# A group-normalised 3x3 convolution with the TensorE array as four 64x64 tiles, the residual added by VectorE in place

## The edit

- Matmuls have 64 rows and 64 columns and address four tiles of the array in turn. Each tile holds one image (or half image) and seven output rows; upper and lower halves are two runs of nine taps that add up in one PSUM bank. A group is 28 rows of two images in four banks; there are two sets of banks.
- The tiles of the diagonal leave their result at the partitions of their input (home), the other two at the opposite ones (away). VectorE adds the home banks to x in one instruction of 128 partitions and 784 elements and the away banks in two of 64 partitions and 784, in place in xbuf; obuf is gone, xbuf has eight slots.
- ScalarE writes the upper halves for all 128 partitions straight from x, and the normalised float32; GpSimd subtracts all lower halves, on 128 partitions, in chunks of 29 and 27 rows for most pairs. VectorE has no subtraction left but the first chunk's.
- The first three images and the last are units of their own, an image's two half images on the two halves of the partitions, with a row more at the cut. For these the statistics of the halves are exchanged by two copies.
- The coefficients of a unit are one unbroken chain on VectorE, with the statistics of channel neighbours swapped ahead of the aggregation. The weights' signs are made on GpSimd; the TensorE warm-up is 32 matmuls over four tiles instead of 50 over two, ahead of the wait for the weights. The first unit's loads and that of the weights are issued by SyncE and ScalarE together.

```diff
-XRING = 4
-ORING = 4
-TRING = 2
 NRING = 2
-WARM_UP = 25
+XRING = 8
+HRING = 3
+WARM_UP = 8
+HEAD, TAIL = 3, 1
...
+    units = ([Unit(True, i) for i in range(HEAD)]
+             + [Unit(False, i) for i in range(HEAD, B - TAIL, 2)]
+             + [Unit(True, i) for i in range(B - TAIL, B)])
...
+    def chunks(k):
+        if units[k].split:
+            return [(0, 16), (16, 30)]
+        if k <= HEAD:
+            return [(0, 15), (15, 29), (29, 43), (43, 56)]
+        return [(0, 29), (29, 56)]
...
+    def stat_blocks(k):
+        if units[k].split:
+            return [(0 if n < 2 else 1, W + n * BN, W + (n + 1) * BN) for n in range(4)]
+        return [(0 if n < 4 else 1, n * 448, (n + 1) * 448) for n in range(7)]
...
+            def lo(k, c):
+                a, b = chunks(k)[c]
+                if k < EARLY and c == 0:
+                    pool.wait_ge(xnorm_early, k + 1)
+                else:
+                    pool.wait_ge(xnorm_ready, xnorm_before(k, c) + 1)
+                pool.wait_ge(hi_ready, chunks_before(k) + c + 1)
+                nc.gpsimd.tensor_tensor(at(halves[:, k % HRING, 1, :], a, b), at(xnorm[:, k % NRING, :], a, b),
+                                        at(halves[:, k % HRING, 0, :], a, b), ALU.subtract).then_inc(lo_ready, 1)
+            for k in range(NU):
+                for c in range(len(chunks(k))):
+                    if (k, c) != (0, 0):
+                        lo(k, c)
...
-            def lo_b(pair, slot, some, first=False):
-                a, b = chunks(first)[some[0]][0], chunks(first)[some[-1]][1]
-                dve.wait_ge(hi_ready, chunks_done(pair, some[-1], first))
-                if first and some[0] == 0:
-                    dve.wait_ge(lo_a_first, 1)
-                else:
-                    dve.wait_ge(lo_a_ready, lo_a_done(pair, some[-1], first))
-                nc.vector.tensor_tensor(half_rows(1, slot, LOW, a, b), rows(xnorm[HIGH, slot, :], a, b),
-                                        half_rows(1, slot, HIGH, a, b), ALU.subtract).then_inc(lo_b_ready, len(some))
-            def evacuate(pair, s, g):
-                b0, n = GR[g][0], len(GR[g])
-                dve.wait_ge(conv_done, pair * NB + b0 + n)
-                x_part = xbuf[:, s, b0 * BN:(b0 + n) * BN].rearrange("p (n m) -> p n m", m=BN)
-                out_part = obuf[:, s, b0 * BN:(b0 + n) * BN].rearrange("p (n m) -> p n m", m=BN)
-                nc.vector.scalar_tensor_tensor(out_part, psum[:, b0:b0 + n, 0:BN], 1.0 / SCALE, x_part,
-                                               ALU.mult, ALU.add).then_inc(evacuated, 1)
...
+            def hi(k, c):
+                a, b = chunks(k)[c]
+                s = k % XRING
+                nc.scalar.activation(at(halves[:, k % HRING, 0, :], a, b), at(xbuf[:, s, :], a, b), ACT.Identity,
                                      bias=coef[:, s, 1:2], scale=coef[:, s, 0:1]).then_inc(hi_ready, 1)
...
+            w_copy()
             deviation(0)
...
+            for k in range(NU):
+                act.wait_ge(coef_ready, 2 * (k + 1))
+                if k == 0:
+                    act.wait_ge(pads_ready, 2 * HEAD)
+                if k >= HRING:
+                    act.wait_ge(conv_done, 2 * first_group[k - HRING + 1])
+                if k >= NRING:
+                    act.wait_ge(lo_ready, chunks_before(k - NRING + 1) - 1)
+                for c in range(len(chunks(k))):
+                    if c == 0:
+                        hi(k, c)
+                        if k >= EARLY:
+                            normalise(k, c)
+                    else:
+                        normalise(k, c)
+                        hi(k, c)
+                if k + 1 < NU:
+                    deviation(k + 1)
...
+            def gather(k):
+                n = len(stat_blocks(k))
+                st = stats[:, k % 2]
+                dve.wait_ge(blocks_ready, blocks_before(k + 1))
+                nc.vector.stream_shuffle(st[:, n:2 * n, :], st[:, 0:n, :], [i ^ 1 for i in range(32)]).then_inc(coef_step, 1)
+                if units[k].split:
+                    dve.wait_ge(coef_step, steps_before(k) + 1)
+                    nc.vector.tensor_copy(stats[LOW, k % 2, 8:16, :], stats[HIGH, k % 2, 0:8, :]).then_inc(coef_step, 1)
+                    nc.vector.tensor_copy(stats[HIGH, k % 2, 8:16, :], stats[LOW, k % 2, 0:8, :]).then_inc(coef_step, 1)
+            def aggregate(k):
+                n = 16 if units[k].split else 14
+                dve.wait_ge(coef_step, steps_before(k + 1) - 3)
+                nc.vector.bn_aggr(own[:], stats[:, k % 2, 0:n]).then_inc(var_ready, 1)
+                dve.wait_ge(var_ready, k + 1)
+                nc.vector.tensor_scalar(var[:], own[:, 1:2], QUARTER, EPS * QUARTER,
                                         ALU.mult, ALU.add).then_inc(coef_step, 1)
...
+            def scale(k):
+                s = k % XRING
+                dve.wait_ge(std_ready, k + 1)
                 nc.vector.reciprocal(inv[:], std[:]).then_inc(coef_step, 1)
...
+                dve.wait_ge(coef_step, steps_before(k + 1) - 1)
                 nc.vector.tensor_scalar(dev[:], var[:], inv[:], std[:], ALU.mult, ALU.add).then_inc(coef_step, 1)
...
+                dve.wait_ge(coef_step, steps_before(k + 1))
                 nc.vector.reciprocal(coef[:, s, 0:1], dev[:]).then_inc(coef_ready, 1)
...
+                dve.wait_ge(coef_ready, 2 * k + 1)
+                nc.vector.tensor_scalar(coef[:, s, 1:2], own[:, 0:1], -1.0, coef[:, s, 0:1],
+                                        ALU.mult, ALU.mult).then_inc(coef_ready, 1)
...
+            def add_home(k, i):
+                e = first_group[k] + i
+                bank = 2 * (e % 2)
+                dve.wait_ge(conv_done, 2 * (e + 1))
+                rows = blocks_of(k, i, False)
+                nc.vector.scalar_tensor_tensor(rows, psum[:, bank:bank + 2, 0:BN], 1.0 / SCALE, rows,
+                                               ALU.mult, ALU.add).then_inc(home_done, 1)
+            def add_away(k, i):
+                e = first_group[k] + i
+                bank = 4 + 2 * (e % 2)
+                rows = blocks_of(k, i, True)
+                for here, there in ((LOW, HIGH), (HIGH, LOW)):
+                    nc.vector.scalar_tensor_tensor(rows[here], psum[there, bank:bank + 2, 0:BN], 1.0 / SCALE, rows[here],
+                                                   ALU.mult, ALU.add).then_inc(away_done, 1)
...
+            unit_stats(0, range(4))
+            coefficients(0)
+            early_normalise(0)
+            unit_stats(1, range(1))
+            early_lo()
+            unit_stats(1, range(1, 4))
+            coefficients(1)
+            early_normalise(1)
+            for k, u in enumerate(units):
+                if k >= 1:
+                    add_home(k - 1, units[k - 1].parts - 1)
+                    add_away(k - 1, units[k - 1].parts - 1)
+                if k + 2 < NU:
+                    unit_stats(k + 2, range(len(stat_blocks(k + 2))))
+                if not u.split:
+                    add_home(k, 0)
+                    add_away(k, 0)
+                if k + 2 < NU:
+                    coefficients(k + 2)
+            for j in range(2):
+                add_phase(NU - 1, j)
...
+            pe.wait_ge(filler_ready, 1)
+            for _ in range(WARM_UP):
+                for n, (lanes, cols) in enumerate(((LOW, LOW), (HIGH, HIGH), (LOW, HIGH), (HIGH, LOW))):
+                    pe.matmul(psum[cols, 3 + 4 * (n // 2), 0:448], filler[lanes, 0:CO], filler[lanes, :], start=True, stop=True)
...
+            def convolve(k, i, j):
+                u = units[k]
+                e = first_group[k] + i
+                bank = 2 * (e % 2) + j
+                start = u.top + 28 * i + 14 * j
+                c = chunk_of(k, min(start + 14, 29 if u.split else H - 1))
+                tiles = [(LOW, LOW, start, bank), (HIGH, HIGH, start, bank),
+                         (LOW, HIGH, start + BR, 4 + bank), (HIGH, LOW, start + BR, 4 + bank)]
+                for half in range(2):
+                    if half == 0:
+                        pe.wait_ge(hi_ready, chunks_before(k) + c + 1)
+                        if j == 0 and e >= 2:
+                            pe.wait_ge(home_done, homes_before(e - 1))
+                            pe.wait_ge(away_done, away_before(e - 1))
+                    elif (k, c) == (0, 0):
+                        pe.wait_ge(lo_early, 1)
+                    else:
+                        pe.wait_ge(lo_ready, chunks_before(k) + c)
+                    for n, t in enumerate(ORDER):
                         dy, dx = t // KW - 1, t % KW - 1
-                        a, b = max(n * BR, -dy), min((n + 1) * BR, H - dy)
                         left, right = max(0, -dx), min(W, W - dx)
-                        for img, cols in enumerate((LOW, HIGH)):
-                            outs = psum[cols, n, 0:BN].rearrange("p (h w) -> p h w", w=W)
```

(179 more changed lines are left out.)

326 lines of the change are left out of this document (70 added, 256 removed).

## The computation

```python
def reference(x, L0_conv_W):                 # x (32, 64, 56, 56) float32, W (64, 64, 3, 3)
    def _L0_conv_ref(x, W):
        cw = jnp.clip(W, -1.0, 1.0)
        bw = cw + jax.lax.stop_gradient(jnp.sign(W) - cw)        # the sign of W
        return jax.lax.conv_general_dilated(x, bw, window_strides=(1, 1), padding=((1, 1), (1, 1)),
                                            dimension_numbers=('NCHW', 'OIHW', 'NCHW'))
    def _gn(v, G=32, eps=1e-05):                                 # groups of two channels
        g = v.reshape(B_, G, C_ // G, H_, W_)
        m = jnp.mean(g, axis=(2, 3, 4), keepdims=True)
        s = jnp.var(g, axis=(2, 3, 4), keepdims=True)
        return ((g - m) / jnp.sqrt(s + eps)).reshape(v.shape)
    return x + _L0_conv_ref(_gn(x), L0_conv_W)
```

## The kernel as it stood

| | before |
|---|---|
| device time, median of 3 | 254.74 us |
| profiled execution, span | 253.0 us |
| TensorE matmuls busy | 207.7 us (82%) |
| VectorE busy | 235.4 us (93%) |
| ScalarE busy | 170.1 us (67%) |
| GpSimd busy | 123.8 us (49%) |
| DMA queue 1, share of 16 engines' span | 63.1% |

### Its profile

The page is one execution under the profiler, slowest core; times in us unless marked ns, Lnnn a source line. Parts: engine busy times, 40 slices in busy tenths (PEclk is TensorE's granted clock), DMA queues, the critical chain, the costliest instruction groups (busy, mean ns, idle before and its releaser), DMA issues.

```text
span 253.0 us, 5764 instructions
## 1 busy us (share of the span) xinstructions
PE 207.7 (82%) x2084; PEld 121.8 (48%) x2084; DVE 235.4 (93%) x455; ACT 170.1 (67%) x209; POOL 123.8 (49%) x74
## 2 busy tenths in 40 slices
PE   1959779798888979888897988889798887979895
PEld 0436446454544545454454545445454544547562
DVE  4899999999999999999999999999999999998793
ACT  2195868849395784939579493967939396795910
POOL 0058786808356380835638083562807356281820
PEclk9999999999999999999999999999999999999999
DMA  6990009588584957848495784859578494405148
GB/s 209 398 418 17 0 9 291 213 230 267 123 288 139 279 203 210 284 110 275 155 285 206 203 281 113 252 182 288 204 197 285 108 286 192 202 0 214 41 192 316
DMA packets 10025, 51.64 MB, mean 204 GB/s; under 512 B 1120, under 2 KB 1632, under 8 KB 10016
## 3 DMA queue, kind: packets, MB, share of 16 engines
q1 hardware_dynamic: 10016, 51.53, 63.1%
HBM read 25.84 MB, written 25.69 MB: 204 GB/s over the span
## 4 chain that ended last, share of the span: by engine, by line
issue 46%; POOL 34%; DVE 10%; PE 5%; DMA 2%; SPq 1%; POOLq 1%; ACT 0%; DVEq 0%
POOL halves L228 34%; PE psum L631 5%; DVE halves L451 3%; DVE stats L365 3%; DMA xbuf<-in_x_dram 2%; DVE xnorm L429 1%; POOL halves L238 1%; DVE obuf L460 1%; SPq L163 1%; POOLq L227 0%; DVE own L380 0%; DVE halves L438 0%; POOLq L249 0%; SPq L160 0%; DVE dev L414 0%
## 5 line engine op out<-in xcount | busy, mean ns | idle before, releaser
L631 PE MATMUL psum<-halves,w_taps 128*64 128x440 f16 (+3 forms) x2016 | 200.0, 352 | 36.0 <-DVE halves L451 19.1
L631 PEld LDWEIGHTS psum<-halves,w_taps 128*64 128x64 f16 x2016 | 117.7, 110 | 118.3 <-issue 27.4
L228 POOL TENSOR_TENSOR halves<-xnorm,halves 64x784 f16<-64x784 f32 (+2 forms) x64 | 116.2, 1817 | 115.4 <-ACT halves L269 98.9
L263 ACT ACTIVATE xnorm<-xbuf,coef 128x784 f32<-128x784 f32 (+1 forms) x59 | 59.9, 1037 | 53.4 <-DVE coef L422 53.0
L451 DVE TENSOR_TENSOR halves<-xnorm,halves 64x784 f16<-64x784 f32 (+2 forms) x61 | 82.4, 1353 | 4.5 <-POOL halves L228 2.7
L365 DVE BATCH_NORM_STATS2 stats<-xbuf 128x6 f32<-128x448 f32 x112 | 65.6, 614 | 0.5 <-DMA xbuf<-in_x_dram 0.4
L460 DVE SCALAR_TENSOR_TENSOR obuf<-psum,xbuf 128x896 f32<-128x896 f32 x64 | 61.2, 963 | 3.7 <-PE psum L631 1.9
L269 ACT CAST halves<-xnorm 128x784 f16<-128x784 f32 (+1 forms) x59 | 49.2, 834 | 0.4
L274 ACT CAST halves<-xnorm 64x784 f16<-64x784 f32 (+1 forms) x59 | 48.4, 843 | 1.1
L259 ACT ACTIVATE std<-var,zero 128x1 f32<-128x1 f32 x16 | 4.7, 295 | 8.9 <-DVE var L403 8.6
L238 POOL TENSOR_TENSOR halves<-xnorm,halves 64x784 f16<-64x784 f32 (+2 forms) x4 | 7.0, 1754 | 1.8 <-DVE halves L451 1.6
(11 more groups left out here) (23 smaller groups left out, 25.0 us busy)
## 6 DMA issues: line engine op xcount, KB each, us to landing
xbuf<-in_x_dram SPq DMA_DIRECT2D x15, 896.0 KB, 5.9
out_dram<-obuf SPq DMA_DIRECT2D x15, 896.0 KB, 7.5
xbuf<-in_x_dram SPq DMA_DIRECT2D x15, 672.0 KB, 6.9
out_dram<-obuf SPq DMA_DIRECT2D x15, 672.0 KB, 7.9
out_dram<-obuf SPq DMA_DIRECT2D x3, 448.0 KB, 3.2
xbuf<-in_x_dram SPq DMA_DIRECT2D x2, 448.0 KB, 4.1
xbuf<-in_x_dram SPq DMA_DIRECT2D x3, 224.0 KB, 5.4
out_dram<-obuf SPq DMA_DIRECT2D x1, 224.0 KB, 2.0
```

Source lines behind the costliest of these rows:

```text
L228: nc.gpsimd.tensor_tensor(half_rows(0, slot, LOW, a, b), rows(xnorm[LOW, slot, :], a, b), half_rows(1, slot, LOW, a, b), ALU.subtract).the ...
L263: nc.scalar.activation(xnorm[:, slot, a * W:b * W], xbuf[:, s, a * W:b * W], ACT.Identity, bias=coef[:, s, 1:2], scale=coef[:, s, 0:1]).th ...
L631: mm = pe.matmul(outs[:, a - n * BR:b - n * BR, left:right], w_taps[:, t, :], half_rows(img, slot, ALL, a + dy, b + dy)[:, :, left + dx:ri ...
```

## Expected

VectorE, busy 93% of the span, was taken to bound the old kernel, and TensorE the changed one: 13.5 us to the first convolution, 202 of matmuls, 5 of stalls, about 5 for the end, 226 us; range 217 to 240.

## On the chip

The kernel now needs 11.4% less time.

The kernel takes 225.82 us, the median of 4 runs (225.73 to 225.85), against 254.73 us before: a ratio of 0.886, 95% interval 0.8845 to 0.8878. The profiled span is 224.1 us.

The account below looks back on a forecast made before the run.

Parts of the forecast that it names:

- VectorE's load per pair: VectorE's work per image pair after the change: about 12.3 us, against some 14.5 before.
- The additions: VectorE's evacuations of PSUM: 0.96 us each at 784 elements, 5.8 us per image pair against 3.9.
- The unbroken chain of coefficients: VectorE's coefficients per image pair, now one unbroken chain: about 2.2 us.
- Seven statistics in a row: VectorE's statistics per image pair: 7 x 614 ns = 4.3 us.
- TensorE becoming the bound: TensorE takes over the bound from VectorE: 72 quads, 12.6 us per pair, against about 12.3 us on VectorE.
- The milder danger: Milder form of the four tiles not running together on TensorE: quads of 210 ns, giving 265 us in all.
- The size of that bound: TensorE's matmul time: about 175 ns per quad, 12.6 us per pair, 202 us for sixteen pairs.
- The columns: TensorE's column time at 2.4 GHz: 163 ns for four tiles of 392, 187 ns for a couple of 448.
- the surplus over the columns: Time per TensorE quad beyond its columns: the same 10 to 19 ns as with two tiles.
- The start: First convolution begins at about 13.5 us instead of 15.76, through a single image with half the statistics.
- The stalls: TensorE's stalls in the first units and at hand-overs, with VectorE nearly as loaded: 5 us.
- the end: Last addition and store: about 5 us, against 3 us after the last addition began before.

## Looking back

### Why the time came out where it was predicted, and which steps were off

The prediction was that VectorE, freed of its subtraction of the second image's lower halves, would stop holding up TensorE, and that the kernel would take 226 us; it took 225.8, against 254.7 before.

**The main cause is shown.** In the kernel before, VectorE was busy for 93% of the span, and TensorE stood idle for 36 us ahead of its convolution matmuls. With VectorE's subtraction of the second image's lower halves cut from 8 to 14 rows at a time to one, and nothing else changed, the old kernel took 224.9 us, with two tiles as before. With that subtraction put back on VectorE in the changed kernel, it took 311.6 us, in spite of four tiles. What brought the 29 us is the subtraction taken off VectorE, its own work and its waiting for GpSimd together: 27.7 us of them are TensorE's idle time between matmuls, which fell from 34.2 to 6.5 us. The four tiles are the means: both images' upper and lower halves stay on their own partitions, so one GpSimd subtraction covers 128 partitions, and 784 elements take 1.68 us there, where on 64 they took 1.67 (with VectorE's subtraction cut) to 1.83 us (in the kernel before).

**VectorE's load per pair** was forecast at 12.3 us and came out at 11.7. The additions were right: 0.96 us for 784 elements, six per pair, was an estimate from 896 and 448 elements, and 0.96 to 0.97 was measured. The unbroken chain of coefficients took 2.1 us (2.2 forecast). Seven statistics in a row took 3.8 us, not 7 x 614 ns = 4.3, as neighbours overlap. From one pair to the next (start us, duration us):

```profile
110.15 3.78 DVE L320 BATCH_NORM_STATS2 stats<-xbuf 128x6 f32<-128x448 f32 x7
...
121.83 3.79 DVE L320 BATCH_NORM_STATS2 stats<-xbuf 128x6 f32<-128x448 f32 x7
```

TensorE takes 11.8 us for a pair (72 quads of 164 ns), so the two are within 2% of each other. Beside that, VectorE with the 12.3 us that were forecast would have stayed the bound.

**TensorE becoming the bound** was right: from about 59 us on it was busy without a gap. The milder danger that was named, quads slowed to 210 ns, did not come: a quad (one matmul of some 329 ns on each tile) begins every 164 ns, so all four tiles run together. The Trainium skill, in "TensorEngine Tiling (Array Packing)", section "Key Properties", has it that different tiles can load weights and multiply in parallel. This trace agrees, with 4,608 matmuls, each with its own weight load, in 193.2 us.

**The size of that bound was the first miss**: 175 ns per quad were forecast, 202 us in all; measured were 164 ns in the steady part and 193.2 us. Two terms were off. The columns were taken as 392 per matmul, and 448 before; by the counts of each form they average 383 and 437, as six of nine taps have 385 (440 before) and blocks at an image's edge a row less. So a quad's columns take 160 ns, not 163. The larger miss is the surplus over the columns, taken as 10 to 19 ns from 90 matmuls that took 9.28 us. That stretch belongs to the first pair, which is still being produced while it is multiplied, and its weight loads show two waits of 0.5 us inside it (start us, duration us, [idle before]):

```profile
20.54 1.50 PEld L631 LDWEIGHTS psum<-halves,w_taps 128*64 128x64 f16 x18 [0.74 <-ACT halves L283]
...
22.57 3.20 PEld L631 LDWEIGHTS psum<-halves,w_taps 128*64 128x64 f16 x36 [0.54 <-ACT halves L274]
...
26.28 3.18 PEld L631 LDWEIGHTS psum<-halves,w_taps 128*64 128x64 f16 x36 [0.51 <-issue]
```

Behind these waits two couples began 0.53 and 0.49 us after the one before, the others some 0.19, which alone is 14 of the 206 ns per couple. In the old kernel with the subtraction cut, a whole pair of 126 matmuls took 12.02 us without a gap. Its couples began 187 ns apart on average where the columns take 182, and the convolution took 193.3 us of TensorE's time instead of 200.0. So outside the hand-overs the surplus is 4 to 5 ns with two tiles and with four, and both come to 193 us.

**The start was the second miss**: 13.5 us were forecast for the first convolution, and it began at 18.7, later than the 15.8 before. The forecast counted the smaller first image and half the statistics, and overlooked the weights. Their load was now issued on ScalarE behind two loads of the first image and landed at 8.4 us; three operations on GpSimd took 5.7 us, and the first square root stood on ScalarE behind the copies of the weights, so VectorE waited 6.35 us for it. With that load issued first, the convolution began at 13.9 us and the kernel took 221.6 us.

**The two misses cancelled**: 5.2 us too little at the start and 8.8 too much in the matmuls. The stalls (5 us forecast, 6.5 measured) and the end (5 forecast, 5.6 measured) were close. The sum also left out the 1.7 us by which the device time exceeds the profiled span. The direction is confirmed, and so is the mechanism, that VectorE's subtraction held TensorE up; the closeness of 226 to 225.8 owes something to chance. Not settled is how much the single images at the head and the end are worth, since no run changed them alone.

### What to carry to other kernels

When one engine is full and the next one waits for it, ask first whether the work can be laid out so that an operation disappears from the full engine; here the layout made a half-filled engine do twice the partitions in the same time. A surplus per matmul should be read from a stretch in which nothing is waited for, and one way to find such a stretch is to shrink the suspected producer and look again. After a change of layout, follow the first instruction's chain to each of its inputs: a small load of weights issued behind two others cost 4.3 us.

### What the runs showed of the hardware

In these runs a VectorE subtraction with both inputs in SBUF stood still while GpSimd was at one of its own. In the old kernel with VectorE's subtraction cut to one row, 56 elements took 0.21 us with GpSimd idle and up to 1.7 us beside it, ending with GpSimd's instruction. In the changed kernel with the second image's subtraction put back on VectorE, 1624 elements took 4.66 us, of which about 3 us ran beside GpSimd, while 1512 took 1.72 us with GpSimd idle. GpSimd waited for VectorE as well. These are subtractions of one pair in the old kernel:

```profile
118.27 1.93 DVE L451 TENSOR_TENSOR halves<-xnorm,halves 64x784 f16<-64x784 f32 x1
...
120.36 4.04 POOL L228 TENSOR_TENSOR halves<-xnorm,halves 64x784 f16<-64x784 f32 x2 [1.00 <-ACT halves L269]
...
121.44 1.43 DVE L451 TENSOR_TENSOR halves<-xnorm,halves 64x784 f16<-64x784 f32 x1
...
125.50 0.97 DVE L451 TENSOR_TENSOR halves<-xnorm,halves 64x784 f16<-64x784 f32 x1
...
126.70 0.97 DVE L451 TENSOR_TENSOR halves<-xnorm,halves 64x784 f16<-64x784 f32 x1
```

VectorE's last two met an idle GpSimd and took 0.97 us each; the first two took 1.93 and 1.43 us, 1.4 us more in all. GpSimd's two beside the second of these took 4.04 us, where twice 1.67 are 3.3. VectorE's additions of 784 elements, with one input in PSUM, took 0.96 to 0.98 us whether GpSimd was at a subtraction or idle. The Trainium skill, in "SBUF — State Buffer", section "Who interferes with whom", says that a VectorE instruction with two SBUF inputs contends with a GpSimd instruction that reads SBUF, and that one with at most one SBUF input outside the two-port modes does not. These runs agree, with 0.21 against up to 1.7 us for the one and 0.96 to 0.98 us for the other. The prediction had not counted on this: part of what the old subtraction cost VectorE was waiting for GpSimd, and moving it all to GpSimd ends that too. By an estimate that waiting alone did not hold TensorE up: VectorE was busy for 14.4 of the 14.8 us of a pair, so without the 1.4 us it would still have needed 13.0, more than the 12.0 us of TensorE's matmuls. No run tried that.

TensorE's granted clock fell once in the trace of the changed kernel between 20 us and the last matmul. After TensorE had been idle from 40.5 to 43.1 us, the trace shows (stretch, busy us of PE, PEld, DVE, ACT and POOL, granted clock, DMA share, GB/s):

```profile
40.50:43.00 2.50, 0.00 (x0) 0.00 (x0) 2.41 (x4) 2.50 (x4) 0.77 (x1) 1.00 0.00 0
...
44.00:45.00 1.00, 1.00 (x19) 1.00 (x15) 1.00 (x3) 1.00 (x3) 0.86 (x2) 0.50 0.94 192
45.00:46.00 1.00, 1.00 (x19) 1.00 (x15) 1.00 (x3) 1.00 (x2) 0.84 (x1) 0.50 0.66 207
46.00:47.00 1.00, 1.00 (x20) 0.96 (x16) 0.96 (x4) 1.00 (x2) 0.97 (x1) 0.50 0.48 116
```

At 0.50, which is 1.2 GHz, 13 matmuls began in each of these microseconds (the counts above take in those under way at an edge), against 24.4 in the steady part (1,219 in 50 us). The price shows in three stretches of 144 matmuls, of which the middle one has the low clock:

```profile
34.28 6.17 PE L481 MATMUL psum<-halves,w_taps 64*64 64x392 f16 x144 [1.90 <-DVE xbuf L388]
...
43.08 7.85 PE L481 MATMUL psum<-halves,w_taps 64*64 64x392 f16 x144 [2.63 <-DVE xbuf L388]
...
51.88 6.17 PE L481 MATMUL psum<-halves,w_taps 64*64 64x392 f16 x144 [0.95 <-DVE xbuf L388]
```

That is 1.7 us, beside the 2.6 us of waiting itself.
